# The last stage's end in an order of its own: two half units, buffers by parity, outputs shared with POOL

**Profiler page.** One profiled execution on the slowest core, in us unless ns is written; L12 is line 12 of the kernel. 1 busy time (PEld: TensorE's weight loads), 2 busy tenths in 40 slices (PEclk: granted clock), 3 DMA queues, 4 the chain that ended last, 5 costly groups with the idle time before them and its releaser, 6 DMA issues.

```text
span 262.6 us, 6587 instructions
## 1 busy us (share of the span) xinstructions
PE 225.3 (86%) x1958; PEld 174.0 (66%) x1958; DVE 208.2 (79%) x637; ACT 189.7 (72%) x727; POOL 155.6 (59%) x267
## 2 busy tenths in 40 slices
PE   0995987889999998999999999999999998868550
PEld 0993333657878777788878878877888687455240
DVE  1799999969779978759989998998999877655531
ACT  2467675788987887779877987897799768673541
POOL 6423407586788798567686868685766845412101
PEclk9999899999999999999999999999999999997895
DMA  5970000000000000000000010001001000101103
GB/s 126 232 235 0 2 0 1 0 4 0 4 1 2 2 1 2 0 5 1 2 0 2 1 44 2 0 5 40 1 2 44 0 2 0 45 0 40 40 12 78
DMA packets 10167, 6.45 MB, mean 25 GB/s; under 512 B 832, under 2 KB 9824, under 8 KB 10128
## 3 DMA queue, kind: packets, MB, share of 16 engines
q1 hardware_dynamic: 9984, 5.77, 8.9%
q0 software_dynamic: 144, 0.21, 0.4%
HBM read 3.88 MB, written 2.10 MB: 23 GB/s over the span
## 4 chain that ended last, share of the span: by engine, by line
PE 49%; ACT 17%; issue 13%; DVE 11%; POOL 6%; DMA 2%; ACTq 1%; DVEq 0%; POOLq 0%
PE bank L860 10%; PE bank L941 6%; PE bank L762 5%; PE pair L848 5%; PE bank L854 5%; ACT xn L659 3%; ACT bt L599 3%; PE bank L729 3%; PE bank L965 3%; PE bank L966 2%; PE bank L976 2%; PE bank L974 2%; ACT bank L588 2%; ACT junk L577 2%; DMA w_sb<-w_in 2%
## 5 line engine op out<-in xcount | busy, mean ns | idle before, releaser
L588 ACT ACTIVATE bank<-bank,rsn 128x512 f32<-128x512 f32 x32 | 21.1, 661 | 21.0 <-PE bank L762 20.8
L1209 DVE TENSOR_TENSOR x<-bank,wx 128x512 f32<-128x512 f32 x32 | 21.9, 684 | 16.4 <-ACT bank L588 13.4
L860 PE MATMUL bank<-x,sg 64*64 64x256 f32 x256 | 34.6, 385 | 0.0
L860 PE MATMUL bank<-xg,sg 64*64 64x256 f32 x256 | 33.8, 376 | 0.0
L848 PE MATMUL pair<-x,turned_bc 64*64 64x256 f32 x224 | 29.6, 376 | 0.0
L459 POOL TENSOR_TENSOR y<-ysum,zs 128x256 f32<-128x256 f32 x32 | 23.5, 734 | 9.4 <-DVE ysum L1232 9.3
L854 PE MATMUL bank<-st,bt 64*64 64x256 f32 x128 | 20.8, 395 | 6.0 <-ACT bt L599 5.1
L392 POOL TENSOR_TENSOR rb<-mse,halfn 128x2 f32<-128x2 f32 x32 | 23.5, 735 | 2.5
L860 PEld LDWEIGHTS bank<-xg,sg 64*64 64x64 f32 x256 | 21.4, 133 | 4.8
L432 POOL TENSOR_TENSOR frs<-fmo,halfn 128x8 f32<-128x8 f32 (+1 forms) x10 | 13.8, 1382 | 17.6 <-DVE fmo L1299 17.5
L389 POOL TENSOR_TENSOR mse<-msb,eps_all 128x2 f32<-128x2 f32 x32 | 8.0, 249 | 26.2 <-ACT junk L579 26.0
(11 more groups left out here) (185 smaller groups left out, 755.9 us busy)
## 6 DMA issues: line engine op xcount, KB each, us to landing
x_all<-x SPq DMA_DIRECT2D x16, 128.0 KB, 4.0
out<-o_all SPq DMA_DIRECT2D x16, 128.0 KB, 2.4
cm<-consts SPq DMA_DIRECT2D x1, 640.0 KB, 5.4
w_sb<-w_in SPq DMA_DIRECT2D x1, 480.0 KB, 4.5
cm<-consts POOLq DMA_DIRECT2D x1, 128.0 KB, 4.0
wo_sb<-w_out SPq DMA_DIRECT2D x1, 128.0 KB, 4.6
bcb_sb<-bc_bias SPq DMA_DIRECT2D x1, 96.0 KB, 3.7
wr_sb<-w_r SPq DMA_DIRECT2D x1, 64.0 KB, 4.4
```

Of the source, the lines that this page charges most:

```text
L588: nc.scalar.activation(x_ps[:], x_ps[:], ACT.Silu, scale=rsn[:, par:par + 1]).then_inc(S["x_silu"], 1)
L860: mm = nc.tensor.matmul(y_ps[half(h)], sg[half(h), a, r], rx(x, r)[half(h)], start=start, stop=stop)
L1209: vec.tensor_tensor((x1, xg)[a][:, par].rearrange("p (a e) -> p a e", e=P), x_ps[:].rearrange("p (a e) -> p a e", e=P), wx[:, par, a].unsq ...
```

**Starting point.**

- time, median (3 runs): 264.73 us
- profiled execution: 264.38 us, span 262.6 us
- busy over the span: TensorE 225.3 us (86%), VectorE 208.2 (79%), ScalarE 189.7 (72%), POOL 155.6 (59%)
- chain that ended last: TensorE 49%, ScalarE 17%, issue 13%, VectorE 11%, POOL 6%
- last output computed, span ends: about 258.7 us, 262.6 us

**Reference program.**

```python
x = x + _layernorm(_L0_attn_ref(_layernorm(x, axis=-1), ...), axis=-1)   # state-space block, 32 heads
x = x + _layernorm(_L0_ffn_ref(_layernorm(x, axis=-1), ...), axis=-1)
# the second block, on its normalized input x:
x_prev = jnp.concatenate([jnp.zeros((B, 1, C), x.dtype), x[:, :-1, :]], axis=1)
xr = mu_r * x + (1.0 - mu_r) * x_prev
xk = mu_k * x + (1.0 - mu_k) * x_prev
r = jax.nn.sigmoid(jnp.einsum('btc,dc->btd', xr, W_r))
k = jnp.einsum('btc,dc->btd', xk, W_k)
k_act = jnp.square(jax.nn.relu(k))
out = r * jnp.einsum('btc,dc->btd', k_act, W_v)
```

**Modification.** Chunk 7 becomes two units (7 and 8) of two tiles each. Buffers of the second block are doubled and chosen by chunk parity, and the late units get PSUM banks that the first block has stopped using. After the loop each engine runs a list of its own, `last_ffn`. The `kr` buffer goes (relu and square work in place), the last residual is written into `o_all`, and the outputs of chunks 4 and 5 go from ScalarE to POOL. The first residual of chunk 6 moves ahead of the last step. A store of each half unit replaces the store of chunk 7. The main of the diff:

```diff
-FFN_STEPS = NT + 3 * NQ + 3
+LAST_SPLIT = 2
+UNITS = [(c * NQ, c * NQ + NQ) for c in range(NC_ - 1)] + [(NT - NQ, NT - NQ + LAST_SPLIT), (NT - NQ + LAST_SPLIT, NT)]
...
-        def ffn_bank(name, c):
-
-            return bank[{"t": 7, "k": 0, "r": 1, "v": 2}[name]] if c >= NC_ - 2 else ffn_ps
+        def ffn_bank(name, u):
+
+            late = {5: (7, 7, 0, 1), 6: (7, 2, 0, 7), 7: (4, 5, 6, 3), 8: (4, 5, 6, 2)}
+            return bank[late[u]["tkrv".index(name)]] if u in late else ffn_ps
...
+        xn2 = flat(dt_all).rearrange("p (q d) -> p q d", d=D)
+        curT = sb("curT", 128, 2 * B, L)
+        prevT = sb("prevT", 128, 2 * B, L)
...
+        ka = sb("ka", 128, 2 * B * L)
+        th = sb("th", 128, 2 * NQ, D)
         wv_half = sb("wv_half", 128, D)
-        ff = sb("ff", 128, NQ, D)
-        f2 = sb("f2", 128, NQ, D)
...
+        def ahead(u):
+
+            return u - 2 if u < NC_ - 1 else NC_ - 3
...
+        rounds = []
+        for c in range(2, NC_ + 1):
+            rounds.append((column2(lo(c - 2)), column2(lo(c - 2)) + (2 * NQ if c >= 4 else NQ), c - 2, c - 4))
+        for u2, u3 in ((7, -1), (8, -1), (-1, 5), (-1, 6), (-1, 7), (-1, 8)):
+            first, n = (column2(lo(u2)), n_of(u2)) if u2 >= 0 else (column3(lo(u3)), n_of(u3))
+            rounds.append((first, first + n, u2, u3))
...
+            for u in range(NC_ - 1, len(UNITS)):
+                sp_.wait_ge(C["outv"], hi(u))
+                for h in range(2):
+                    sp_.dma_start(rows(h)[NC_ - 1][:, lo(u) % NQ:lo(u) % NQ + n_of(u)],
+                                  o_all[64 * h:64 * h + 64, tiles_in(u)]).then_inc(stored, 16)
...
+            def pool_outputs(u, part):
+                pool.wait_ge(C["norm_bias"], round3(u) + 1)
+                pool.wait_ge(C["outv"], lo(u) + part.start)
+                for i in range(lo(u), hi(u))[part]:
+                    pool.wait_ge(C["res"], i + 1)
+                    nc.gpsimd.tensor_scalar(o_all[:, i], o_all[:, i], fnb[:, column3(i):column3(i) + 1], None,
+                                            ALU.add).then_inc(C["outv"], 1)
...
+            def last_ffn():
+                rstd(6)
+                carry(6)
+                gated(NT - 1, NQ - 1, 1)
+                factors(7)
+                pool_outputs(4, slice(0, 2))
+                rstd(7)
+                pool_outputs(4, slice(2, 4))
+                factors(8)
+                carry(7)
+                rstd(8)
+                rstd(9)
+                pool_outputs(5, slice(0, 4))
+                for k in range(10, len(rounds)):
+                    rstd(k)
...
+            def last_ffn():
+                late_o(NT - 2)
+                normed(6, slice(0, 2))
+                late_yt(NT - 1)
+                late_ysq(NT - 1, 1)
+                normed(6, slice(2, 4))
+                late_o(NT - 1)
+                k_relu(5)
+                turned_x(6)
+                k_square(5)
+                gate_r(5)
+                normed(7)
+                k_relu(6)
+                k_square(6)
+                turned_x(7)
+                normed(8)
+                gate_r(6)
+                k_relu(7)
+                k_square(7)
+                turned_x(8)
+                gate_r(7)
+                k_relu(8)
+                k_square(8)
+                gate_r(8)
+                outputs(6)
+                outputs(7)
+                outputs(8)
...
+            def turn_normed(u):
+                pe.wait_ge(C["normed"], hi(u))
+                if u == 0:
                     pe.wait_ge(S["weights"], 4)
+                elif u < 6:
+                    pe.wait_ge(C["f"], hi(u - 1))
+                elif u == 6:
+                    pe.wait_ge(C["k_relu"], 6)
+                elif u == 7:
+                    pe.wait_ge(S["sg_ready"], NT)
                 else:
-                    pe.wait_ge(C["f"], c * NQ)
-                for q in range(NQ):
-                    mm = nc.tensor.transpose(ffn_bank("t", c)[:, q * 128:q * 128 + 128], xn2[:, q], c_("ident"))
+                    pe.wait_ge(C["shifted"], 8)
+                for k, i in enumerate(range(lo(u), hi(u))):
+                    mm = nc.tensor.transpose(ffn_bank("t", u)[:, k * 128:k * 128 + 128], xn2[:, slot(i)], c_("ident"))
                 mm.then_inc(C["tr_ps"], 1)
...
+            def project_k(u, general, part=(0, 1)):
+                pe.wait_ge(C["tr_sb"], u + 1)
+                if u == 0:
                     pe.wait_ge(s_mix, 6)
+                elif u == 6:
+                    pe.wait_ge(S["t_sb"], NT)
+                    pe.wait_ge(S["zt_sb"], NT)
+                elif u == 7:
+                    pe.wait_ge(S["sg_ready"], NT)
+                elif u == 8:
+                    pe.wait_ge(C["k_relu"], 8)
+                k_ps = ffn_bank("k", u)[:, 0:n_of(u) * 128]
+                if 0 in part:
+                    pe.wait_ge(C["shifted"], u + 1)
+                    nc.tensor.matmul(k_ps, w_cur[:, 0], cur[:, columns(u)], start=True, stop=False)
+                if 1 in part:
+                    pe.wait_ge(C["carried"], chunk_of(u) + 1)
+                    nc.tensor.matmul(k_ps, w_prev[:, 0], prev[:, columns(u)], start=False, stop=True)\
+                        .then_inc(C["k_ps"], 1)
...
+            def project_r(u):
+                pe.wait_ge(C["tr_sb"], u + 1)
+                pe.wait_ge(C["shifted"], u + 1)
+                pe.wait_ge(C["carried"], chunk_of(u) + 1)
+                if u < 5:
+                    pe.wait_ge(C["k_relu"], u + 1)
+                elif u == 5:
+                    pe.wait_ge(S["bc_ready"], NT)
+                    pe.wait_ge(S["z_silu"], NT)
+                elif u == 6:
+                    pe.wait_ge(C["th"], 6)
+                elif u == 7:
+                    pe.wait_ge(S["ysum_ready"], NT)
                 else:
-                    pe.wait_ge(C["k_relu"], c)
-                nc.tensor.matmul(ffn_bank("k", c)[:], w_cur[:, 0], cur, start=True, stop=False)
-                nc.tensor.matmul(ffn_bank("k", c)[:], w_prev[:, 0], prev, start=False, stop=True).then_inc(C["k_ps"], 1)
-
...
+            def last_ffn(general):
+                project_k(5, general, (0,))
+                y_turn(NT - 1, 1)
+                project_k(5, general, (1,))
+                y_out(NT - 1)
+                turn_normed(6)
+                project_r(5)
+                project_k(6, general)
+                project_v(5)
+                turn_normed(7)
+                project_r(6)
+                project_v(6)
+                project_k(7, general)
+                turn_normed(8)
+                project_r(7)
+                project_v(7)
+                project_k(8, general)
+                project_r(8)
+                project_v(8)
...
+            def last_ffn(general):
+                stats2(6)
+                moments(6)
+                factor_terms(7)
+                if general:
+                    tokens_general(NT - 1, NQ - 1, 1)
+                summed_y(NT - 1, 1, general)
+                norm_biases(6)
+                last_residual(4)
+                residual(7)
+                stats2(7)
+                moments(7)
+                norm_biases(7)
+                factor_terms(8)
+                residual(8)
+                stats2(8)
+                moments(8)
+                gated_v(5)
+                norm_biases(8)
+                stats3(5)
+                moments(9)
+                gated_v(6)
+                norm_biases(9)
+                last_residual(5)
+                stats3(6)
+                moments(10)
+                gated_v(7)
+                norm_biases(10)
+                last_residual(6)
+                stats3(7)
+                moments(11)
+                gated_v(8)
+                norm_biases(11)
+                last_residual(7)
+                stats3(8)
+                moments(12)
+                norm_biases(12)
+                last_residual(8)
...
                 dve.wait_ge(s2, TABLES_AT)
-                for n in range(NQ, NT + 1):
+                for n in range(NQ, NT):
                     step(n, n % NQ, general)
-                for n in range(NT + 1, FFN_STEPS):
-                    ffn(n)
+                    if n == NT - 2:
+                        residual(6)
+                last_ffn(general)
 
             dve.wait_ge(S["st_zero"], 2)
             fl = dve.value_load(flag_i[0:1, 0:1], min_val=0, max_val=1)
```

More of the change, by code:

```diff
@@ L309, in tiles_in, with lo, hi, slot @@
             return slice(c * NQ, c * NQ + NQ)
[L311 to L317, removed]
+        def lo(u):
+            return UNITS[u][0]
+        def hi(u):
+            return UNITS[u][1] if u >= 0 else 0
+        def tiles_in(u):
+            return slice(lo(u), hi(u))
+        def slot(i):
+            return i // NQ % 2 * NQ + i % NQ
+        def slots(u):
+            return slice(slot(lo(u)), slot(hi(u) - 1) + 1)
+        def columns(u):
+            return slice(slots(u).start * 128, slots(u).stop * 128)
```

(185 more changed lines are left out.)

112 lines of the change are left out of this document (30 added, 82 removed).

**Effect.** New time over old: 0.9699, so faster.

The changed kernel took 256.06 us (median of ten runs, 255.62 to 256.58) against 264.86 us for the kernel before, timed beside it: a ratio of 0.9699 with a 95% interval of 0.9664 to 0.9735, about 3% less. One of the ten runs of the kernel before took 375.85 us, a slow run that the ratio leaves out. The profiled execution took 256.4 us with a span of 254.6 us, 8.0 us less than the span before.

The account below looks back on a forecast made before the run. The prediction took the kernel's end to be bound by a relay between engines, not any one of them. It counted 8.0 us saved less 1.8 given back, net 6.2, so 264.7 - 6.2 = 258.5 us, range 254.5 to 261.5.

Parts of the forecast that it names:

- The last v product comes 8 us earlier: End of the kernel: the last v product was to end near 245.3 us instead of 253.3, 8 us saved on the path.
- One set of buffers and the loop's order: After 231.0 us: these tie chunks 6 and 7 to the r and v products before, delaying their transposes to 235.26 and 244.65.
- The clock: TensorE, 245 to 250 us: granted clock quoted at 0.70; the remaining projections were counted as some 11 us at full clock.
- 1.8 us given back because POOL's outputs stand ahead of the powers: Before the last gate product: four POOL outputs of chunk 5 (3.4 us) delay chunk 6's power and VectorE; 1.8 us charged.
- The ending chain "is the same length": At the very end: statistics, power, residual, output and store take the same length as before, with smaller pieces.
- The way to end slower: Chunk 6's residual, ahead of tile 30's sum, waits for POOL; fixed orders block overlap: about 267 us, slower chance 0.03.

**Why the prediction was right.**

The time, 256.06 us, lies inside the range of 254.5 to 261.5 us and 2.4 us below the 258.5 that was named. The main cause of the 8.8 us: the lists written for the end, with free PSUM banks for chunk 5, let TensorE go from chunk to chunk almost without a wait. Its waits after the first block fell from 6.2 to 1.3 us, and its clock, which had been granted at 0.68 and 0.70 in two stretches, stayed at 1.00 until it was done. By the traces the waits are 4.9 us and the k products at full clock some 3.3 of the 8.46 us by which the last v product comes earlier after the first block. With the lists and banks kept, and the half units, most of the doubled buffers and the POOL outputs undone, the kernel took 259.22 us, so 5.6 of the 8.8 us stay with them; with everything of the change but the new banks it took 262.2 us, so without the new banks some 3 us of the gain are left. The smaller parts that no run undid (a residual moved ahead, work in place) are in both.

- **The last v product comes 8 us earlier.** Right: it was forecast at 245.3 us and ended at 244.69 instead of 253.31, 8.6 us earlier. The forecast was right for the reason that it gave, a relay between engines that leaves TensorE unused. That it came so close is in part luck: it had the copies of chunk 6 end at 234.3 us and then some 11 us of products. The r products of chunk 5 ran under the copies, from 232.07 us on, and from there to the end of the last v product it took 12.6 us; 2.2 us too late and 1.6 us too short cancel to 0.6.
- **"One set of buffers and the loop's order" hold the chunks.** Right in part, and the weights were not told apart. With one set of buffers put back the kernel took 258.67 us, 2.6 us more than with both; with the old PSUM banks 262.2 us, 6.1 us more, of which 1.8 us is the lower clock that came back with the waits. The buffer that mattered most was PSUM: before, chunk 6 could be transposed only after the gate product of chunk 5 had emptied bank 7. For chunk 7 it was the order: its normalizing lacked nothing after 240.68 us, but ScalarE, in the loop's order, did the relu, square and gate of chunk 6 first and began it at 242.97, and TensorE waited 1.32 us for it. The Trainium skill says in "Perfetto Trace Analysis", Matmul Optimizations: "Ensure all 8 PSUM banks are being leveraged to maximize available instruction-level parallelism." This case agrees for chunk 5, with 262.2 us in the one old bank against 256.06; it does not show that all eight are needed, since in the run with the old banks the units after chunk 6 shared four without a wait of TensorE.
- **The clock.** The prediction quoted the granted clock of 0.70 and then counted the projections at full clock, without saying that this is a term of the sum. It is a large one: the k products of chunks 6 and 7 took 3.24 and 3.48 us where one at full clock takes 1.72, and small products added to the kernel before in TensorE's waits, in the old order, brought 3.25 us (265.05 to 261.8; interval 1.1 to 4.5 us) with the clock at 1.00. The two k products, 3.13 us shorter by the trace, account for it. The Trainium skill, "TensorE: Matmul & The Clock Gate", What's actually happening, states that "the default state is throttled, and activity releases the throttle"; this case agrees in that products with no other use kept the clock at 1.00 where it had been 0.68 and 0.70.
- **1.8 us given back because POOL's outputs stand ahead of the powers.** This is the term that failed. The prediction had VectorE wait behind four outputs of chunk 5 (3.4 us on POOL) before the last gate product. It priced an output on POOL by a tensor-scalar of the loading phase, 856 ns; in place the four took 2.47 us, and they ended at 243.51 us, when the statistics that the next power waits for had been ready only since 243.29. POOL's timeline in the changed kernel:

```profile
241.04 2.47 POOL L514 TENSOR_SCALAR o_all<-o_all,fnb 128x128 f32<-128x128 f32 x4 [0.76 <-DVE o_all L1497]
243.48 1.03 POOL L497 TENSOR_TENSOR frs<-fmo,halfn 128x4 f32<-128x4 f32 x1
```

  VectorE does wait there, 0.87 us, but for the power itself (L497) and only 0.2 us for the outputs ahead of it (L514). With the outputs of chunks 4 and 5 back on ScalarE the kernel took 255.71 us, 0.35 less, and runs of both overlap. Without this term the forecast would have been 264.7 - 8.0 = 256.7 us.
- **The ending chain "is the same length".** From the end of the last v product to the end of the last output it grew from 5.41 to 6.61 us, though most pieces are about half as long. VectorE does its list in order, and the gate product of the last unit stands behind the last residual of chunk 6 and the statistics of the unit before. The timeline of VectorE in the changed kernel:

```profile
242.99 0.30 DVE L1467 TENSOR_SCALAR fmo<-fag 128x4 f32<-128x4 f32 x1
...
244.54 0.16 DVE L1476 SCALAR_TENSOR_TENSOR fnb<-fag,frs 128x4 f32<-128x4 f32 x1 [0.87 <-POOL frs L497]
244.63 1.14 DVE L1497 SCALAR_TENSOR_TENSOR o_all<-ff,frs,x_all 128x128 f32<-128x128 f32 x4
...
245.69 0.48 DVE L1491 BATCH_NORM_STATS2 fst<-ff 128x6 f32<-128x128 f32 x2
...
246.70 0.48 DVE L1484 SCALAR_TENSOR_TENSOR ff<-th,bank 128x128 f32<-128x128 f32 x2
```

  L1484, the gate product, starts 2.0 us after its v product ended at 244.69. So something was given back in the place that the prediction named, VectorE's order, but 1.2 us in all, and hardly for POOL's outputs. With chunk 7 as one unit the last residual of chunk 6 stands in the last unit's chain too, and the stretch was as long, 6.54 us. A list with that residual put last was not run. From the end of the last output to the end of the span it then took 3.30 us instead of 3.88, with stores half as large.
- **The sum, by the two traces:** 8.46 us less from the end of the last W_out product, TensorE's last of the first block, to that of the last v product (230.44 to 253.31 before, 230.28 to 244.69 after), 1.20 more to the last output, 0.58 less to the end, and 0.16 earlier at the start: 8.0 us, the difference of the spans.
- **The way to end slower**, the residual of chunk 6 moved ahead and waiting for POOL, did not come (it was put at about 267 us): from the sum of tile 29 to that of tile 30 it takes 5.72 us before and 5.73 after.
- **The half units.** Chunk 7 as one unit took 257.51 us: the split is worth 1.45 us. In that kernel TensorE waits 1.3 us for the copies of a whole chunk, which the other half now fills, and the stores of a whole chunk take 0.6 us longer after the last output.

**What to carry to other kernels.**

The end of a software pipeline deserves an order of its own: write down what the unit on the path waits for between two chunks, and look first for a buffer, a PSUM bank included, that the finished stages have left free. Price TensorE's waits twice, once for the idle time and once for the clock that the following products run at, and read both from the trace; products that nobody needs, put into the waits, show cheaply how much is clock. A cost of a moved instruction counts only if its engine holds somebody up there: compare its end with the time at which the next input is ready.

**What was not expected of the hardware.**

The granted clock fell although no single wait of TensorE after 230 us was longer than 1.7 us: 0.70 in the kernel before from 245 to 250 us, behind waits of 1.32 and 1.66 us, and 0.56 with the old banks from 235 to 240 us, behind waits of 0.78, 1.13 and 1.26 us. With chunk 7 as one unit, waits of 1.33 and 1.26 us left it at 1.00, and so did waits of 1.45, 0.77, 0.21 and 1.26 us with the half units, doubled buffers and POOL outputs undone; what sets these cases apart no run here shows. Nor did one program always get the same clock: of the fourteen runs of the kernel before that were timed beside the experiments, four took 262.25 to 263.13 us at a mean granted clock of 0.977 or 0.978, the others 264.74 to 265.78 us at 0.964 to 0.971. So a part of the gain, some 2 us in those four, depends on which clock the kernel before was granted. And a POOL tensor-scalar of 128x128 took 0.65 us in the mean at the end of the kernel, against 0.86 us in the loading phase, so a row of the same shape from another phase was a poor price.
